# Identity matmuls ahead of the first q and k, and a new local order of every engine, in an eight-core image block

## The chip, the cores and the metric

The kernel runs on all 8 cores of one Trainium2 chip. Every core runs the same program on its own 32 of the 256 images, and no core waits for another. The metric is the device time of the slowest core in microseconds. TensorE (PE) is the matrix engine, and its weight loads are shown apart as PEld; VectorE is DVE, ScalarE is ACT, GpSimd is POOL, and SyncE (SP) issues the DMAs.

## The reference

The input is 256 images of 7x7 positions and 256 channels. With N = 49 tokens an image:

```python
x = x + proj(softmax(q k^T * hd**-0.5 + rpb) v) + b      # q,k,v from groupnorm(x); 16 heads, all 49 tokens
t = tokens(x)
t = t + softmax(causal(q k^T / sqrt(256))) v @ wo.T      # q,k,v from layernorm(t); one head
xf = layernorm(t)
w = softmax(top2(xf @ gate_W + gate_b))                  # 2 of 4 experts for each token
expert = LN(relu(LN(xf @ W1 + b1) * g1 + be1) @ W2 + b2) * g2 + be2
out = t + sum(w * expert[chosen]) + xf
```

All of it is computed in f32; W1 and the gate are applied as split products of a high and a low part.

## The kernel before

A core takes its images in four blocks of 8 (392 tokens). A block runs through stages: A is the groupnorm and the q, k and v of the first attention, B the first attention, C the second one, which stores its tokens to DRAM. Then tiles of 128 tokens are read back, three to a block, and pass the experts (stages D and E) and the store (F); a fifth, short block takes the last 32 tokens. Stage S is the set-up: loads, masks, and products of the weights. Blocks of different stages run interleaved.

Block 0 of stage A is cut into images 0 to 1 and 2 to 7 (`parts`, L70), so that an operation's index there counts parts: gn_square:0:0 and gn_square:0:1, then gn_square:1:0 for the whole block 1. q and k come in 128-column halves, so block 0 has qkv:0:0 to 0:7; q_out:0:0, 0:1 and k_out:0:0, 0:1 evict the small part, q_out:0:2, 0:3 and k_out:0:2, 0:3 the large one. k_out takes four ScalarE instructions, one for each of the four heads that share 64 partitions, the other three masked to zero (`head_mask`).

**What sets the order.** One list written out by hand, `SCHEDULE` (L131), names every operation as name:block:index. `run` (L602) goes through it for each engine and issues those operations that this engine has, so the list gives each engine's own order and nothing else; between engines only semaphores order (`Signal`, L100). SP's DMAs are in it too (load_w, load_xf, load_xt, load_t2, store_t2, store_out). An engine that waits holds everything behind it in its own list.

The list also hands out PSUM. Results of most matmuls go to a ring of six banks, `ring_ps`; `Ring` (L265) numbers the operations named in `IN_RING` in the order of the list, operation n takes bank n mod 6, and `take` (L752) lets TensorE wait until the result of operation n - 6 has been read. So a moved operation changes the banks, and with them what those behind it wait for. The scores of attention 1 have a tile of their own, `s_ps` (`scores`, L856), which `add_rpb` (DVE, L1604) empties pair by pair.

**Operations that the change and the prediction touch.** At the start: GpSimd writes the identity (`ident`, L1871). load_xf fetches a block's features; `gn_square` (ACT, L1151) and `gn_sums` (DVE, L1553 and L1556) take the sums of block and part, `gn_stat` (PE, L825) averages them over a group, `gn_scale` (DVE, L1594) writes the normalized `xn`, and `qkv` (PE, L837) multiplies it with two passes of 128 rows (CC = 2); `q_out` (L1164) and `k_out` (L1178) evict on ScalarE; `scores` (L871) needs both. In block 0, k_out:0:2 and 0:3 must be done before scores:0:1.

Further on: `shift` (L1949) and `scale_probs` (L1956) of the softmax and `residual_bias` (L1941) are GpSimd's, over a whole tile each; `gate_weights` (L1792) is a small VectorE operation. In the experts, `h1` (PE, L764 to L766) multiplies with W1, `h1_sq` (ACT) squares, `h1_rstd` (POOL, L1861) takes the root, `h1_scale` (ACT, L1347) scales, `turn_h` (PE, L1047) transposes, `h_out` (ACT, L1368) evicts, and `z` (PE, L1069 and L1075) multiplies with W2. `base` (POOL, L1988) starts the sum of a block in one of the two halves of `acc` and waits there until `store_out` of two blocks before has read it.

## Time and profile before

| | us |
|---|---|
| median of three runs (266.49 to 267.0) | 266.71 |
| the profiled execution: its own time | 266.71 |
| its span, on the slowest core (core 4) | 264.5 |
| spans of the eight cores | 262.6 to 264.5 |
| PE busy, core 4 | 245.5 (93%) |
| PEld busy | 200.6 (76%) |
| ACT busy | 201.5 (76%) |
| POOL busy | 188.3 (71%) |
| DVE busy | 186.7 (71%) |

The span runs from a core's first instruction to its last; the execution's own time also holds what lies around it. The page divides the span into 40 slices of 6.6 us; a digit is the busy share in tenths:

```profile
PE   0697999999999999999999999999999999899963
...
DVE  2648999999999999977973676627545534446871
ACT  4184867884985699999999767799689986995760
POOL 8906997587896499999884475863188465878792
PEclk9999999999999999999999999999999999999995
```

Slices 0 to 3 are the set-up and block 0's first stages; the last two are the short fifth block. From about 25 us the blocks run interleaved. A row of a timeline names the start and the busy time in us, the engine, the line, the operation, what it writes and reads, and the shape; in brackets stands the engine's idle time just before, and what ended it.

### The profile page before, as it was taken

Reading aid. Unit: us, or ns where it says so; the run is one execution under the profiler, and the core shown is the slowest. Engines: PE = TensorE matmul, PEld = TensorE weight load, DVE = VectorE, ACT = ScalarE, POOL = GpSimd, SP = SyncE. Lnnn points to the kernel's source line nnn. Section 1 sums busy time; section 2 is a strip of 40 time slices with the busy share of each in tenths; the row PEclk is TensorE's granted clock in tenths of the full one; section 3 lists DMA queues with packets and bytes.
Section 4 is the critical chain, followed back from the end, with each engine's and each line's share of the span. In section 5 each row is a group of like instructions: output and inputs, shape, how many; then the busy total and the mean of one; then the engine's idle time right before and its main releaser. Section 6 shows DMA issues by size and latency. Waiting matters only on the chain. (4 is left out here: it accounts for less than half of the span.)

```text
span 264.5 us, 6703 instructions; the slowest of 8 cores (262.6 to 264.5 us)
## 1 busy us (share of the span) xinstructions
PE 245.5 (93%) x2246; PEld 200.6 (76%) x2246; DVE 186.7 (71%) x494; ACT 201.5 (76%) x537; POOL 188.3 (71%) x200
## 2 busy tenths in 40 slices
PE   0697999999999999999999999999999999899963
...
DVE  2648999999999999977973676627545534446871
ACT  4184867884985699999999767799689986995760
POOL 8906997587896499999884475863188465878792
PEclk9999999999999999999999999999999999999995
...
GB/s 131 217 236 289 238 20 2 33 92 0 2 64 62 61 4 2 2 62 62 62 2 0 2 4 57 65 62 0 61 63 2 0 15 51 17 0 2 61 0 64
...
## 3 DMA queue, kind: packets, MB, share of 16 engines
...
q8 instruction: 18, 0.29, 0.5%
...
## 5 line engine op out<-in xcount | busy, mean ns | idle before, releaser
L1075 PE MATMUL ring_ps<-w,h 128*128 128x256 f32 x192 | 45.3, 379 | 0.0
L1075 PEld LDWEIGHTS ring_ps<-w,h 128*128 128x128 f32 x192 | 36.5, 190 | 5.1
L2016 POOL TENSOR_TENSOR acc<-acc,tmp 128x256 f32<-128x256 f32 x48 | 35.0, 729 | 5.3 <-issue 1.3
L1386 ACT ACTIVATE z_sq_out<-ring_ps,root_eps 128x256 bf16<-128x256 f32 x48 | 22.5, 477 | 12.0 <-PE ring_ps L1075 10.7
L1949 POOL TENSOR_TENSOR logit<-logit,lmax 128x784 f32<-128x784 f32 x16 | 25.7, 1607 | 7.0 <-DVE lmax L1615 6.8
L1861 POOL TENSOR_TENSOR z_r<-z_ss,minus_half 128x2 f32<-128x2 f32 (+1 forms) x25 | 17.4, 697 | 15.8 <-ACT z_sq_out L1386 15.6
L837 PE MATMUL ring_ps<-xn,wqkv 128*128 128x392 f32 (+2 forms) x80 | 26.9, 489 | 1.6 <-DVE xn L1594 1.6
L1956 POOL TENSOR_TENSOR prob<-prob,rden 128x784 f32<-128x784 f32 x16 | 26.0, 1629 | 2.6 <-DVE rden L1624 2.6
L1329 ACT ACTIVATE h_sq_out<-ring_ps,root_eps 128x256 bf16<-128x256 f32 x48 | 22.5, 480 | 4.4 <-PE ring_ps L766 3.6
L1861 POOL TENSOR_TENSOR h_r<-h_ss,minus_half 128x2 f32<-128x2 f32 (+1 forms) x25 | 17.3, 695 | 11.6 <-ACT h_sq_out L1329 11.5
L1861 POOL TENSOR_TENSOR ln_r<-ln_vpe,minus_half 98x1 f32<-98x1 f32 (+2 forms) x21 | 13.5, 650 | 13.0 <-DVE ln_vpe L1644 7.4
L1347 ACT ACTIVATE h_tok<-ring_ps,h_r 128x256 f32<-128x256 f32 x48 | 19.8, 479 | 3.6 <-POOL h_r L1861 3.4
L1178 ACT ACTIVATE k_sb<-ring_ps,k_b,head_mask 128x392 f32<-128x392 f32 (+2 forms) x40 | 21.1, 630 | 1.8 <-PE ring_ps L837 1.8
L837 PEld LDWEIGHTS ring_ps<-xn,wqkv 128*128 128x128 f32 x80 | 15.8, 230 | 7.8 <-DVE xn L1594 1.7
L1833 DVE SCALAR_TENSOR_TENSOR tmp<-ring_ps,z_s,g 128x256 f32<-128x256 f32 x48 | 21.0, 479 | 0.9
L1827 DVE TENSOR_TENSOR z_s<-z_r,g_w 128x2 f32<-128x2 f32 x24 | 8.6, 356 | 18.4 <-POOL z_r L1861 16.4
L764 PE MATMUL ring_ps<-w_hi,xe_h 128*128 128x512 f32 x48 | 20.8, 433 | 0.0
L1368 ACT ACTIVATE h<-ring_ps,be,g 128x384 f32<-128x384 f32 x32 | 20.2, 691 | 0.6 <-PE ring_ps L1047 0.6
L1203 ACT ACTIVATE prob<-logit 128x784 f32<-128x784 f32 x16 | 14.1, 888 | 6.4 <-POOL logit L1949 6.4
L766 PE MATMUL ring_ps<-w_hi,xe_l 128*128 128x512 f32 x48 | 18.9, 395 | 0.0
L765 PE MATMUL ring_ps<-w_lo,xe_h 128*128 128x512 f32 x48 | 18.9, 394 | 0.0
L1620 DVE TENSOR_REDUCE pden<-prob 128x16 f32<-128x784 f32 x16 | 15.3, 959 | 2.7 <-ACT prob L1203 2.7
...
## 6 DMA issues: line engine op xcount, KB each, us to landing
...
```

Of the source, the lines that this page charges most:

```text
L764: pe.matmul(to, w_hi(c), x_hi(c), start=(c == 0 and not begun), stop=False)
L837: mm = pe.matmul(to[:, 0:(images[1] - images[0]) * N], wqkv[:, c, o * P:(o + 1) * P], of_images(xn, images)[:, c, :], start=(c == 0), stop ...
L1075: mm = pe.matmul(to[:, e * C:(e + 1) * C], h[:, row, tok], w2[:, row, :], start=False, stop=(e == 1 and c == CC - 1))
L1178: last = act.activation(k_sb[:, c, images[0]:images[1], h, :], made.rearrange("p (i n) -> p i n", n=N), ACT.Identity, bias=k_b[:, c, h:h + ...
L1329: last = act.activation(h1_sq_out[:, e, :], bank(s, "h1", i)[:, e * C:(e + 1) * C], ACT.Square, bias=root_eps[:, 0:1], scale=C ** -0.5, ac ...
L1368: act.activation(h[:, k, 0:w], bank(s, "turn_h", k)[:, 0:w], ACT.Relu, bias=be1[:, k:k + 1], scale=g1[:, k:k + 1]).then_inc(h_relued.sem, 1)
L1386: last = act.activation(z_sq_out[:, e, :], bank(s, "z", i)[:, e * C:(e + 1) * C], ACT.Square, bias=root_eps[:, 0:1], scale=C ** -0.5, accu ...
L1833: dve.scalar_tensor_tensor(out=tmp[:, n % SLOTS, :], in0=bank(s, "z", i)[:, e * C:(e + 1) * C], scalar=z_s[:, i, e:e + 1], in1=g2[:, 2 * h ...
L1861: return pool.tensor_tensor(to, of, minus_half[0:of.shape[0], 0:n], ALU.pow)
L1949: pool.tensor_tensor(logit[:, p % 2, :, :], logit[:, p % 2, :, :], lmax[:, p % 2, :].unsqueeze(2).to_broadcast([P, HEADS, N]), ALU.subtrac ...
L1956: pool.tensor_tensor(prob[:, p % 2, :, 0:N], prob[:, p % 2, :, 0:N], rden[:, p % 2, :].unsqueeze(2).to_broadcast([P, HEADS, N]), ALU.mult) ...
L2016: pool.tensor_tensor(mine, mine, tmp[:, n % SLOTS, :], ALU.add).then_inc(combined.sem, 1)
```

## The change

`warm` is a new operation of TensorE in stage S. It waits for the identity and multiplies it with itself, f32, 128x128, into `s_ps`, whose first real use is scores:0:0, later in TensorE's own order; nothing reads these results. warm:0:0 issues four such matmuls ahead of gn_stat:0:0, warm:0:1 three between gn_stat:0:0 and gn_stat:0:1, and warm:0:2 six behind gn_stat:0:1, ahead of qkv:0:0.

The list is written anew. No other operation comes or goes, and no function other than `warm` and the dictionary that names it to `run` is touched; most operations move by one to a few places in their engine's order. In ScalarE's order q_out:0:1 now stands ahead of k_out:0:0, gn_square:1:0 ahead of q_out:0:3, and h_out:2:7 behind h1_sq:3:3, ahead of h1_scale:3:2 and two z_sq. In VectorE's, gn_scale:0:1 and tail_masks stand ahead of v_bias, and row_max:0:3 ahead of w1_center:0:0. In GpSimd's, w2_off:0:2 and 0:3 move from behind base:0:0 to the stage of ln1_rstd:1:3, scale_probs:3:0 behind h1_rstd:0:5, residual_bias:3:0 behind scale_probs:3:2, and h1_rstd:3:1 ahead of base:3:0. In TensorE's, scores:0:3 goes behind turn_probs:0:1, attend:0:0 ahead of turn_probs:0:2. In SP's, only load_xt:1:0 moves, ahead of load_xf:3:0. The opening of the list and the places named, before and after:

```diff
@@ -51,6 +51,7 @@
 TT = 3
+WARM = (4, 3, 6)
 SLOTS = 3
...
 SCHEDULE = """
-load_xf:0:0 load_xf:0:1 load_w:0:0 load_w:0:1 zero_ffn:0:0 gn_square:0:0 gn_sums:0:0 load_w:0:7 masks:0:0 load_w:0:2
-group_mean:0:0 zero_prob:0:0 gn_stat:0:0 gn_square:0:1 gn_sums:0:1 zero_e2:0:0 gn_moments:0:0 gn_stat:0:1
-gn_moments:0:1 gn_rstd:0:0 q_bias:0:0 gn_center:0:0 gn_rstd:0:1 gn_scale:0:0 k_bias:0:0 qkv:0:0 gn_center:0:1
-v_bias:0:0 qkv:0:1 load_xf:1:0 q_out:0:0 load_xt:0:0 zero_v:0:0 load_w:0:3 gn_scale:0:1 qkv:0:2 qkv:0:3 load_w:0:4
-k_out:0:0 gn_sums:1:0 qkv:0:4 q_out:0:1 k_out:0:1 qkv:0:5 q_out:0:2 qkv:0:6 q_out:0:3 load_w:0:5 gn_square:1:0 qkv:0:7
-k_out:0:2 v_bias_out:0:0 tail_masks:0:0 load_w:0:6 scores:0:0 k_out:0:3 proj_bias:0:0 residual_bias:0:0 gn_stat:1:0
-add_rpb:0:0 row_max:0:0 scores:0:1 shift:0:0 v:0:0 add_rpb:0:1 gn_moments:1:0 exp:0:0 row_max:0:1 scores:0:2
-sum_probs:0:0 y_product:0:0 shift:0:1 add_rpb:0:2 scale_probs:0:0 exp:0:1 v:0:1 row_max:0:2 y_hi:0:0 sum_probs:0:1
-v_place:0:0 shift:0:2 scores:0:3 gn_center:1:0 v_place:0:1 turn_probs:0:0 scale_probs:0:1 turn_probs:0:1 y_lo:0:0
...
-ln1_rstd:0:3 turn_xn1:0:1 v:1:1 gn_rstd:2:0 ln1_shift:0:2 ln1_shift:0:3 load_xf:3:0 ln1_norm:0:2 add_rpb:1:0
-load_xt:1:0 ln1_norm:0:3 b2_off:0:0 v_place:1:0 turn_xn1:0:2 turn_xn1:0:3 scores:1:1 row_max:1:0 v_place:1:1
...
-h1_rstd:0:0 sum1:1:0 h1_scale:0:0 h1_rstd:0:1 h1:0:3 t2:1:0 h1_sq:0:2 w2_off:0:2 t2:1:1 gate:0:0 w2_off:0:3 h1_sq:0:3
-store_t2:1:0 h1_rstd:0:2 h1_scale:0:1 h1:0:4 gate_copy:0:0 h1_rstd:0:3 h1_scale:0:2 gate_weights:0:0 scale_probs:3:0
...
-add_rpb:3:2 v:3:1 residual_bias:3:0 h1_scale:0:5 row_max:3:2 v_place:3:0 ln2_stats:1:0 scores:3:3 v_place:3:1
...
-gate_weights:3:0 z_sq:2:0 h_out:2:6 h1:3:2 z_rstd:2:0 h1_sq:3:1 combine:2:0 h1:3:3 base:3:0 h1_sq:3:2 acc_start:2:0
-turn_h:2:7 h1_sq:3:3 z:2:1 h1_rstd:3:1 load_t2:4:0 h1_rstd:3:2 h1_scale:3:1 h1_rstd:3:3 h1_scale:3:2 z:2:2 gather:2:0
-h1_scale:3:3 z_sq:2:1 turn_h:3:0 z_sq:2:2 z_rstd:2:1 turn_h:3:1 h1:3:4 h_out:2:7 combine:2:1 z_rstd:2:2 h_out:3:0
...
+load_xf:0:0 load_xf:0:1 load_w:0:0 warm:0:0 load_w:0:1 gn_square:0:0 gn_sums:0:0 zero_ffn:0:0 load_w:0:7 masks:0:0
+load_w:0:2 group_mean:0:0 zero_prob:0:0 gn_stat:0:0 warm:0:1 gn_square:0:1 gn_sums:0:1 zero_e2:0:0 gn_moments:0:0
+gn_stat:0:1 warm:0:2 gn_moments:0:1 gn_rstd:0:0 q_bias:0:0 gn_center:0:0 gn_rstd:0:1 gn_scale:0:0 k_bias:0:0 qkv:0:0
+gn_center:0:1 qkv:0:1 q_out:0:0 qkv:0:2 load_xf:1:0 q_out:0:1 load_xt:0:0 qkv:0:3 k_out:0:0 zero_v:0:0 gn_scale:0:1
+load_w:0:3 tail_masks:0:0 qkv:0:4 k_out:0:1 v_bias:0:0 qkv:0:5 load_w:0:4 q_out:0:2 gn_square:1:0 gn_sums:1:0 qkv:0:6
+q_out:0:3 qkv:0:7 k_out:0:2 v_bias_out:0:0 scores:0:0 proj_bias:0:0 k_out:0:3 load_w:0:5 residual_bias:0:0 gn_stat:1:0
+add_rpb:0:0 row_max:0:0 scores:0:1 load_w:0:6 shift:0:0 v:0:0 add_rpb:0:1 gn_moments:1:0 exp:0:0 row_max:0:1
+scores:0:2 sum_probs:0:0 y_product:0:0 shift:0:1 add_rpb:0:2 scale_probs:0:0 exp:0:1 v:0:1 row_max:0:2 y_hi:0:0
+sum_probs:0:1 v_place:0:0 shift:0:2 turn_probs:0:0 turn_probs:0:1 gn_center:1:0 v_place:0:1 scores:0:3 scale_probs:0:1
...
+b1_off:0:0 gn_stat:2:0 v:1:0 ln1_shift:0:1 residual:0:3 load_xt:1:0 ln1_norm:0:0 scores:1:0 gn_moments:2:0
...
+ln1_shift:0:2 ln1_shift:0:3 load_xf:3:0 xn1_out:0:0 add_rpb:1:0 xn1_out:0:1 ln1_norm:0:2 b2_off:0:0 scores:1:1
...
+add_rpb:2:2 ln1_rstd:1:3 ln1_norm:1:2 w2_off:0:2 ln1_shift:1:3 turn_xn1:1:2 xn1_lo:1:0 ln1_norm:1:3 scores:2:3
+row_max:2:2 w2_off:0:3 xn1_out:1:2 turn_xn1:1:3 xn1_lo:1:1 qkv:3:2 xn1_lo:1:2 xn1_out:1:3 shift:2:2 q_out:3:0
...
+h1_sq:0:5 h1_scale:0:4 h1_rstd:0:5 v:3:1 add_rpb:3:2 scale_probs:3:0 h1_scale:0:5 v_place:3:0 row_max:3:2
+scale_probs:3:1 scores:3:3 ln2_stats:1:0 v_place:3:1 turn_xn1:2:2 turn_probs:3:0 turn_xn1:2:3 xn1_out:2:2
...
+u:2:0 shift:3:3 h_out:0:0 sum_probs:3:2 h_out:0:1 turn_h:0:2 v1_out:2:0 u:2:1 scale_probs:3:2 u_out:2:0 h_out:0:2
+turn_h:0:3 attend:3:0 u_out:2:1 residual_bias:3:0 attend:3:1 exp:3:3 turn_h:0:4 v1:2:1 h_out:0:3 sum_probs:3:3
...
+h1:3:2 z_rstd:2:0 h_out:2:6 h1_rstd:3:1 h1:3:3 h1_scale:3:1 combine:2:0 base:3:0 h1_sq:3:2 be2_sum:2:0 turn_h:2:7
+h1_sq:3:3 acc_start:2:0 z:2:1 h1_rstd:3:2 load_t2:4:0 h_out:2:7 h1_rstd:3:3 h1_scale:3:2 gather:2:0 z:2:2 h1_scale:3:3
+z_sq:2:1 ln2_stats:4:0 turn_h:3:0 z_rstd:2:1 z_sq:2:2 turn_h:3:1 h1:3:4 ln2_rstd:4:0 h_out:3:0 z_rstd:2:2
...
-    **{n: "S" for n in "load_w masks tail_masks group_mean zero_v zero_prob zero_e2 zero_ffn q_bias k_bias v_bias v_bias_out proj_bias m_product m_hi m_lo "
+    **{n: "S" for n in "load_w warm masks tail_masks group_mean zero_v zero_prob zero_e2 zero_ffn q_bias k_bias v_bias v_bias_out proj_bias m_product m_hi m_lo "
...
+                def warm(s, i):
+                    pe.wait_ge(ident_ready, 1)
+                    for _ in range(WARM[i]):
+                        pe.matmul(s_ps[:, 0, 0:P], ident[:, :], ident[:, :], start=True, stop=True)
...
```

## Rows read from the trace of the kernel before

**Rows 1.** Busy time by windows, core 4: stretch, then busy us (xinstructions) PE to POOL, clock.
```profile
22.07:254.84 232.77, 230.57 (x2169) 189.66 (x2169) 172.43 (x459) 186.74 (x500) 169.86 (x170) 1.00 0.14 40
```

**Rows 2.** TensorE's timeline, cores 0, 4, 5: start, us; instruction; in brackets the idle time before.
```profile
20.83 0.89 PE L871 MATMUL s_ps<-k_sb,q_sb 64*64 64x196 f32 x16 [1.48 <-ACT k_sb L1178]
22.07 0.90 PE L871 MATMUL s_ps<-k_sb,q_sb 64*64 64x196 f32 x16 [1.44 <-ACT k_sb L1178]
22.64 0.85 PE L871 MATMUL s_ps<-k_sb,q_sb 64*64 64x196 f32 x13 [1.46 <-ACT k_sb L1178]
```

**Rows 3.** The gate's line L996, cores 0, 5: min/median/max ns, first to last start, us.
```profile
L996 PE MATMUL ring_ps<-gw,xe_h x6: 252/252/273, 121.0 to 122.1; 128*128 128x8 f32 x6
L996 PE MATMUL ring_ps<-gw,xe_h x6: 252/252/273, 122.8 to 124.0; 128*128 128x8 f32 x6
```

**Rows 4.** Span and mean granted clock of the cores.
```profile
core 0: 263.7 us, clock 0.992
core 4: 264.5 us, clock 0.988
core 5: 263.7 us, clock 0.991
```

**Rows 5.** TensorE's wait (sum, count, longest); VectorE, GpSimd at 127 us: core 0 (last: core 2).
```profile
PE s_ps L871 <- DVE logit L1604: 1.6, 1, 1.6
127.18 2.39 DVE L1792 TENSOR_TENSOR g_rows<-g_w,g_rows 128x12 fp32r<-128x12 f32 x1
127.18 2.35 POOL L1941 TENSOR_TENSOR xb<-xb,proj_b 98x1024 f32<-98x1024 f32 x1
...
128.67 0.17 DVE L1792 TENSOR_TENSOR g_rows<-g_w,g_rows 128x12 fp32r<-128x12 f32 x1
```

**Rows 6.** GpSimd's timeline near 221 us and TensorE's wait there, core 4.
```profile
221.74 1.81 POOL L1988 TENSOR_TENSOR acc<-xe,t_in 128x768 f32<-128x768 f32 x1 [2.60 <-DMA out<-acc]
...
PE ring_ps L1069 <- ACT h L1368: 0.9, 1, 0.9
```

**Rows 7.** ScalarE's timeline from 12 to 18 us, core 4.
```profile
12.51 1.41 ACT L1178 ACTIVATE k_sb<-ring_ps,k_b,head_mask 128x98 f32<-128x98 f32 x4 [1.36 <-PE ring_ps L837]
13.79 0.36 ACT L1164 ACTIVATE q_sb<-ring_ps,q_b 128x98 f32<-128x98 f32 x1
14.02 1.43 ACT L1178 ACTIVATE k_sb<-ring_ps,k_b,head_mask 128x98 f32<-128x98 f32 x4
...
16.66 0.51 ACT L1164 ACTIVATE q_sb<-ring_ps,q_b 128x294 f32<-128x294 f32 x1 [0.78 <-PE ring_ps L837]
17.07 0.84 ACT L1151 ACTIVATE gn_buf<-xf 128x784 f32<-128x784 f32 x1
17.81 4.01 ACT L1178 ACTIVATE k_sb<-ring_ps,k_b,head_mask 128x294 f32<-128x294 f32 x8
```

**Rows 8.** Weight loads of line L837 in two stretches, core 4.
```profile
L837 PEld LDWEIGHTS ring_ps<-xn,wqkv x17: 288/333/333, 9.6 to 13.0; 128*128 128x128 f32 x17
L837 PEld LDWEIGHTS ring_ps<-xn,wqkv x9: 190/190/191, 16.0 to 17.9; 128*128 128x128 f32 x9
```

**Rows 9.** Weight loads in the timeline, core 0 and then core 5.
```profile
13.36 3.50 PEld L837 LDWEIGHTS ring_ps<-xn,wqkv 128*128 128x128 f32 x14 [0.16 <-issue]
16.31 2.39 PEld L837 LDWEIGHTS ring_ps<-xn,wqkv 128*128 128x128 f32 x9 [0.15 <-issue]
```

**Rows 10.** TensorE's timeline from 5 to 10 us, core 4.
```profile
7.37 0.59 PE L825 MATMUL ring_ps<-gn_stats,group_mean 128*128 128x24 f32 x2 [1.42 <-DVE gn_stats L1556]
...
9.59 0.75 PE L837 MATMUL ring_ps<-xn,wqkv 128*128 128x98 f32 x2 [1.62 <-DVE xn L1594]
```

**Rows 11.** GpSimd's timeline from 2 us, core 4: the identity.
```profile
2.18 0.29 POOL L1871 TENSOR_SCALAR_AFFINE_SELECT ident<-ident 128x128 f32<-128x128 f32 x1 [0.24 <-POOL earlier L1869]
```

**Rows 12.** VectorE's first sums of block 1, core 4 and then core 5.
```profile
13.92 0.97 DVE L1553 TENSOR_REDUCE gn_stats<-xf 128x16 f32<-128x784 f32 x1 [1.86 <-DMA xf<-in_x_feat]
16.29 0.97 DVE L1553 TENSOR_REDUCE gn_stats<-xf 128x16 f32<-128x784 f32 x1 [4.03 <-DMA xf<-in_x_feat]
```

More of the change, by code:

```diff
@@ L157 @@
-p1_out:0:0 sum1:0:0 attend:1:1 shift:1:3 v1_out:0:1 qkv:2:2 gn_sums:3:0 o_out:1:0 o_out:1:1 exp:1:2 residual_bias:1:0
-exp:1:3 attend1:0:0 sum_probs:1:2 k_out:2:0 project:1:0 sum_probs:1:3 qkv:2:3 scale_probs:1:2 residual:1:0 attend1:0:1
-k_out:2:1 scale_probs:1:3 turn_probs:1:4 t2:0:0 project:1:1 t2:0:1 w2_off:0:0 turn_probs:1:5 probs_out:1:4
-residual:1:1 turn_probs:1:6 store_t2:0:0 w2_off:0:1 probs_out:1:5 turn_probs:1:7 probs_out:1:6 gn_stat:3:0 scores:2:0
-probs_out:1:7 gn_moments:3:0 ln1_rstd:1:0 w2_center:0:2 w1_sums:0:1 ln1_rstd:1:1 gn_rstd:3:0 w2_center:0:3 add_rpb:2:0
```

159 lines of the change are left out of this document (81 added, 78 removed).

## The prediction

> **What bounds the kernel now.** I read the stages first (busy time by windows), then TensorE's waits, then the same stretch on several cores. From 22.07 to 254.84 us TensorE is busy 230.57 of 232.77 us [rows 1]: the body is a stream of matmuls with hardly a hole, and a microsecond won ahead of it comes out at the end unless a new hole takes it. The cores show that this is so. The second score matmuls (scores:0:1) start at 20.83 us on core 0, 22.07 on core 4 and 22.64 on core 5 [rows 2], and 100 us later the gate's matmuls (L996) still start 1.8 us apart on cores 0 and 5 (121.0 and 122.8) [rows 3]. From scores:0:1 to the end core 5 takes 263.7 - 22.64 = 241.06 us, core 4 242.4 and core 0 242.9 [rows 2, 4]. The surplus over 241.06 is in two waits. On core 0 TensorE waits 1.6 us for add_rpb; on core 4 it waits 0.9 us for h_out, behind a store [rows 5, 6]. So a core's span is the start of scores:0:1, plus 241.06, plus its surplus. The slowest core is core 4 at 264.5 us; the execution's own time is 266.71, so 2.2 us lie around the span, and 266.71 is also the median of the three runs. I carry the 2.2 unchanged.
>
> **What sets scores:0:1.** It waits for ScalarE's k_out [rows 2]. On core 4 ScalarE starts k_out:0:0 at 12.51, which waited for TensorE. Then it runs with one hole, 0.78 us before q_out:0:3 at 16.66, then gn_square:1:0 at 17.07, then the eight instructions of k_out:0:2 and 0:3 from 17.81 [rows 7]. TensorE is slow here: of the 17 weight loads that start from 9.6 to 13.0, the median takes 333 ns, one pass each 3.4/16 = 0.213 us; the nine from 16.0 on take 190 ns [rows 8]. That is the step from 1.2 to 2.4 GHz, which comes at 13.4 us on core 0 (14 loads in 3.50 us from there) and 16.3 on core 5 [rows 9]; their q/k matmuls began at about 9.3 and 9.8. The granted clock reads 1.00 here, so it doesn't show the slow level at the start; the durations do. The rise came 4.1 and 6.5 us after the uninterrupted stream began.
>
> **The thirteen matmuls.** Each is f32 and so two passes of a 128x128 load, as gn_stat's is (x2 in its row) [rows 10]. At 0.213 us a pass the groups of 4, 3 and 6 take 1.70, 1.28 and 2.56 us. The first starts when the identity is there, 2.18 + 0.29 = 2.47 us [rows 11], and ends at 4.2. gn_stat:0:0 ended at 7.37 - 1.42 = 5.95 and, with the 0.59 us that gn_stat:0:1 takes, started at 5.36: the first group is free. The second starts behind its two passes, at 5.8, and ends at 7.1, ahead of gn_stat:0:1 at 7.37: free too, in the hole of 1.42 us in which TensorE waited for VectorE. The third starts at 7.37 + 0.43 = 7.80 and, if the clock is still low, ends at 10.36, where q/k could have started at 9.59 [rows 10]: 0.77 us late. With the clock up before, it would end in time. No row shows how a fast pass of this form runs; scaled by its weight load it is 0.213 x 190/333 = 0.122 us.
>
> **The earlier rise.** Now the uninterrupted stream starts at 7.37 (before it only pauses of some 0.3 us, back to 5.38). With lags of 4.1 and 6.5 us the rise comes at 11.5 to 13.9; counted from 5.38, at 9.5 to 11.9. I take 12.0, nearest to the later start, since the earlier one has pauses. Then q/k start at 10.36, 7.7 passes are slow, and pass 12, whose end releases k_out:0:0, starts at 12.0 + 3.3 x 0.122 = 12.4; with 0.5 us to its end and ScalarE's start (0.58 before: 12.51 against 9.59 + 11 x 0.213) k_out:0:0 starts at 12.9, not earlier than before. So the clock alone gives next to nothing through that instruction; the gain is behind it.
>
> The Trainium skill (TensorE: Matmul & The Clock Gate, Part 1) speaks against full value here: a die with three or more cores in dense matmuls is held at 13/16 of the clock, 1.95 GHz. By that rule a slow microsecond turned fast would give back 1 - 1.2/1.95 = 0.38 instead of 0.5. The granted clock from 22.07 to 254.84 is 1.00 on a kernel that uses all eight cores [rows 1], so the trace doesn't bear it out, and the sum goes by the row.
>
> **ScalarE's new order.** gn_square:1:0 goes ahead of q_out:0:3, and q_out:0:1 ahead of k_out:0:0. Before, from k_out:0:0 to k_out:0:2 it took 17.81 - 12.51 = 5.30 us; the hole of 0.78 is filled or gone, as q/k's second part now runs fast, and q_out:0:1's 0.23 (13.79 is its start, 14.02 the next one's) falls into the wait before. That leaves 4.29, and from k_out:0:2 to scores:0:1 22.07 - 17.81 = 4.26. So scores:0:1 starts at 12.9 + 4.29 + 4.26 = 21.45 on core 4, 0.6 us earlier. Ends: a rise at 9.5 lets k_out:0:0 start at 11.8 and gives -1.7; a rise at 13.9 gives -0.2. On core 5 the next block's load matters: gn_square:1:0 now stands ahead of three evictions, and its data is there at 13.92 on core 4 but 16.29 on core 5 [rows 12]. From there 0.74 + 0.41 + 4.26 us make scores:0:1 start no earlier than 21.70: 0.9 us less than 22.64, whatever the clock does. Core 0, whose rise was early before, can lose some 0.3 us by the late third group.
>
> **The body's order.** Every engine's list is changed by moves of one to a few places; a moved ring operation also changes which operation six places back it must wait for. One move meets a stall that I can price. On core 4 POOL's base:3:0 waited 2.60 us for the store of acc, ran 1.81, and only then came three h1_rstd [rows 6]; ScalarE's h_out:2:7, behind their h1_scale, made TensorE wait 0.9 us. Now h1_rstd:3:1 stands ahead of base:3:0, and h_out:2:7 ahead of h1_scale:3:2: h_out no longer stands behind the store, and what is late next, the other two h1_rstd, comes one step earlier than before. So -0.9 on core 4, bounds 0 and -1.3 (242.4 less 241.06). SP's only move puts load_xt:1:0 ahead of load_xf:3:0; both feed work of later blocks, so I cost it at nothing, and a late load would show as a DMA wait of gn_sums:3:0. The other moves I take as zero: TensorE's remaining idle in the body is what they could win (2.2 us in all [rows 1]); what they could lose is one collision like core 0's, 242.9 - 241.06 = 1.8 us.
>
> **Sum.** Core 4: 264.5 - 0.6 - 0.9 = 263.0. Core 5: 263.7 - 0.9 = 262.8. Core 0: 263.7 + 0.3 if its wait stays, 262.2 if it goes. The slowest of the eight counts; I take 263.1, between 262.8 and core 0's 264.0 and nearest to the two that agree. With 2.2 around it: **265.3 us**, 1.4 less.
>
> **Rivals.** (1) More: the new order also takes holes that I cost at zero, or the rise comes before q/k on every core. The first could win about 1 us of the 2.2; the second ends at core 5's load, 21.70 + 241.06 + 2.2 = 265.0. Together about 264.2. For it: the body's holes are at known places. Against it: core 5's load is late whatever TensorE does.
> (2) The lead is lost in the body. On core 0, at 127 us, a VectorE instruction of 12 elements (L1792) took 2.39 us, and on core 2 0.17; on core 0 POOL's residual_bias started at the same 127.18 and took 2.35 [rows 5]. Whichever of the two engines starts first makes the other wait for its whole instruction; on core 0 it cost the whole lead. All instants now shift, residual_bias:3:0 and the scale_probs move, and eight cores draw anew. One such hit of 1.8 us on a core at 262.2 to 263.0 gives 264.0 to 264.8, so 266.2 to 267.0: about no change. The Trainium skill (SBUF, SBUF: two separate sides) calls this an exclusive lock on the port pair that VectorE and GpSimd share, held for a whole instruction. By that rule the price here is POOL's instruction less the small one, 2.2 us, against the 1.6 to 1.8 that TensorE lost.
> (3) Slower: gn_square:1:0 ahead of q_out:0:3. It decides from the point where the block's load lands later than 16.66 on a core like core 4 (16.66 + 5.41 = 22.07); from there each microsecond of lateness is one of time. The landings differ by 2.4 us between cores 4 and 5; one that much beyond core 5's, at 18.7, makes scores:0:1 24.1 and the time 24.1 + 241.06 + 2.2 = 267.4. For it: it is a wait put ahead of three evictions. Against it: nothing delays the load's issue.
> (4) The identity matmuls don't move the rise. Then q/k are 0.77 us late at the slow pace, but gn_square:1:0 fits into ScalarE's hole and gives 0.74 back, so scores:0:1 stays near 22.0; with core 4's wait gone core 5 decides at about 263.7: 265.9.
>
> **Numbers.** Forecast 0.48, (1) 0.17, (2) 0.16, (3) 0.09, (4) 0.10. About 0.2% (0.53 us) is what a measurement of this kernel can tell from no change: faster is below 266.18, slower above 267.24. Faster: all of the forecast and (1), half of (4): 0.70. Same: most of (2), half of (4): 0.17. Slower: (3) and the tail of (2): 0.13. For 8 in 10 the range runs from 264.0 (rival 1, a little beyond) to 266.9 (nearly all of rival 2), leaving out (3); the forecast's own range is 264.7 to 266.1.
>
> **What would show it.** Right: weight loads of q/k at 190 ns from about 12 us on, q/k starting near 10.3; scores:0:1 at 21 to 21.7 on all cores and 241.1 us from there to the end; no wait for h_out behind base:3:0. Wrong: q/k loads at 333 ns past 14 us; a ScalarE wait for xf before gn_square:1:0 on the slowest core; a span from scores:0:1 to the end off 241.06 by over 0.7, with a TensorE wait that the trace before doesn't have.

## The result, and the profile after

The changed kernel takes 271.96 us (median of its runs), the kernel before 266.86 beside it: 1.0188 times as long, 95% interval 1.0136 to 1.0240, or 5 us slower. Some executions of every kernel take longer, with some cores at a lower clock; they are left out of every ratio here, e3, g3 and h4, where they were many, are given without a median, and h4's profile, which is one of them, isn't read. The profiled execution took 270.79 us, and every core is slower than before, not one unlucky one [rows 4]. Span and mean granted clock by core:

```profile
core 2: 268.6 us, clock 0.981
...
core 4: 267.8 us, clock 0.981
...
core 7: 266.9 us, clock 0.985
```

**Up to scores:0:1.** The first number to look for is the start of scores:0:1, TensorE's timeline on cores 2, 4 and 7 (start, duration, instruction, in brackets the idle time before):

```profile
22.58 1.51 PE L880 MATMUL s_ps<-k_sb,q_sb 64*64 64x196 f32 x16 [2.75 <-ACT k_sb L1187]
...
40.13 1.23 PE L846 MATMUL ring_ps<-xn,wqkv 128*128 128x392 f32 x3 [0.25 <-DVE xn L1603]
...
21.68 1.22 PE L880 MATMUL s_ps<-k_sb,q_sb 64*64 64x196 f32 x16 [2.40 <-ACT k_sb L1187]
...
21.30 0.89 PE L880 MATMUL s_ps<-k_sb,q_sb 64*64 64x196 f32 x16 [1.79 <-ACT k_sb L1187]
...
38.11 1.23 PE L846 MATMUL ring_ps<-xn,wqkv 128*128 128x392 f32 x3 [1.05 <-DVE xn L1603]
```

Core 4 comes to it at 21.68 where 22.07 stood [rows 2]: the opening works, a little; the latest core comes at 22.58, where it came at 22.64. But the hole ahead of it has grown from 1.44 us to 2.40 (1.79 to 2.75 over the cores): TensorE finishes q and k sooner and then waits for ScalarE's eight k_out instructions, which take the same 4 us as before. And the sixteen score matmuls behind the hole take 1.22 and 1.51 us where they took 0.9.

**The clock.** Why they are longer is in busy time by windows, core 2 and then core 7 (stretch, its length, busy us and instructions of PE, PEld, DVE, ACT and POOL, granted clock, DMA share, GB/s):

```profile
19.80:22.50 2.70, 0.03 (x1) 0.00 (x0) 1.77 (x2) 2.52 (x6) 2.70 (x2) 1.00 0.85 227
22.72:26.13 3.41, 3.41 (x36) 2.82 (x35) 1.82 (x6) 0.87 (x1) 0.60 (x1) 0.50 0.90 308
...
22.72:26.13 3.41, 3.41 (x48) 2.79 (x45) 3.27 (x9) 0.87 (x1) 1.31 (x2) 1.00 1.03 288
```

After the hole core 2 is granted 0.50 (1.2 of 2.4 GHz) for 3.41 us and gets 36 matmuls done, where core 7 at 1.00 gets 48. Seven of the eight cores fall so, behind holes of 1.97 to 2.75 us; core 7, with 1.79, doesn't. Before, no core's clock fell between its first rise and the tail.

**From scores:0:1 to the end.** 268.6 - 22.58 = 246.0 us on core 2, 267.8 - 21.68 = 246.1 on core 4, 266.9 - 21.30 = 245.6 on core 7: 4.6 to 5.1 more than the 241.06 of [rows 2, 4]. Core 7 loses as much without a fall, so the fall can't be the whole story. TensorE's waits on core 4 from 22 to 240 us (sum, count, longest):

```profile
PE s_ps L880 <- ACT k_sb L1187: 2.4, 1, 2.4
PE ring_ps L1056 <- DVE tmp L1842: 1.4, 1, 1.4
PE ring_ps L908 <- ACT prob_t L1220: 0.7, 1, 0.7
PE s_ps L880 <- DVE logit L1613: 0.4, 1, 0.4
```

The 0.9 us for h behind base:3:0 [rows 6] is gone. In its place stand 1.4 us for tmp, a bank of the ring that VectorE's combine has to empty. Lining up the same matmuls in core 6 of before (241.05 from scores:0:1 to the end) and core 4 of after gives where the lead goes: 2.5 us by 42 us, of which the fall is 1.7 (half of 3.41), then 0.5 at 104 us, 0.8 from 206 to 213 and 1.3 at 221 to 226. On core 7 the same places cost 1.5 (at 36 to 40), 0.5, 0.8 and 1.4.

**What the places have in common.** GpSimd and VectorE on core 7, and then on core 2, at the first of them:

```profile
33.78 1.50 POOL L1958 TENSOR_TENSOR logit<-logit,lmax 128x784 f32<-128x784 f32 x1
33.81 1.50 DVE L1472 TENSOR_SCALAR g_eq<-g_eq 128x4 f32<-128x4 f32 x1
...
35.81 1.50 POOL L1958 TENSOR_TENSOR logit<-logit,lmax 128x784 f32<-128x784 f32 x1
36.72 0.61 DVE L1472 TENSOR_SCALAR g_eq<-g_eq 128x4 f32<-128x4 f32 x1
```

w1_center:0:0 is an instruction of 4 elements. On core 7 it starts 30 ns after GpSimd's shift:0:3 and is held for the whole of it; gn_scale, behind it on VectorE, makes qkv:1:0 wait 1.05 us. On core 2, whose clock fell, VectorE's instruction comes 0.91 us behind GpSimd's and meets only its end: 0.61, and a wait of 0.25. The fall and the meeting thus pay into the same account, which is why core 7 is no faster. At 102 us it is ln2_shift:0:0, 3 elements, beside shift:2:3, on all eight cores. GpSimd, VectorE and TensorE on core 4:

```profile
102.98 1.51 POOL L1958 TENSOR_TENSOR logit<-logit,lmax 128x784 f32<-128x784 f32 x1
102.98 1.53 DVE L1730 SCALAR_TENSOR_TENSOR ln_b<-ln_mv,ln_r 128x3 f32<-128x3 f32 x1
...
106.56 0.73 PE L880 MATMUL s_ps<-k_sb,q_sb 64*64 64x196 f32 x12 [0.41 <-DVE logit L1613]
```

At 223 us it happens again (GpSimd, VectorE and TensorE on core 4):

```profile
223.28 1.83 POOL L1997 TENSOR_TENSOR acc<-xe,t_in 128x768 f32<-128x768 f32 x1
223.33 1.81 DVE L1836 TENSOR_TENSOR z_s<-z_r,g_w 128x2 f32<-128x2 f32 x1
226.10 0.55 PE L1056 MATMUL ring_ps<-ident,h_tok 128*128 128x128 f32 x3 [1.41 <-DVE tmp L1842]
```

combine:2:0's 2 elements start 50 ns behind base:3:0 and are held for 1.81 us (0.16 where nothing holds them), so the bank comes free late: that is the 1.41. On cores 0, 1, 2, 6 and 7 it is held for 1.68 to 1.70. On cores 3 and 5 it isn't held, and TensorE still waits 1.0 us for tmp, so the meeting is only part of this wait.

### The profile page after: what moved, and what is told of

Its sections match the earlier page's. It is cut to its first block and busy times, and to the rows that moved or that the text cites. A ratio compares the mean times of both kernels' runs of the same rounds, so it can differ in the third digit from the quotient of the medians.

```text
span 268.6 us, 6755 instructions; the slowest of 8 cores (266.5 to 268.6 us)
## 1 busy us (share of the span) xinstructions
PE 252.0 (94%) x2272; PEld 205.8 (77%) x2272; DVE 190.4 (71%) x494; ACT 201.3 (75%) x537; POOL 189.2 (70%) x200
## 5 line engine op out<-in xcount | busy, mean ns | idle before, releaser
L1958 POOL TENSOR_TENSOR logit<-logit,lmax 128x784 f32<-128x784 f32 x16 | 24.9, 1558 | 10.0 <-DVE lmax L1624 9.9
L1965 POOL TENSOR_TENSOR prob<-prob,rden 128x784 f32<-128x784 f32 x16 | 26.6, 1670 | 4.1 <-DVE rden L1633 4.0
L846 PE MATMUL ring_ps<-xn,wqkv 128*128 128x392 f32 (+2 forms) x80 | 24.4, 448 | 0.3 <-DVE xn L1603 0.3
L1836 DVE TENSOR_TENSOR z_s<-z_r,g_w 128x2 f32<-128x2 f32 x24 | 11.3, 470 | 17.7 <-POOL z_r L1870 16.5
L1870 POOL TENSOR_TENSOR ln_r<-ln_vpe,minus_half 98x1 f32<-98x1 f32 (+2 forms) x21 | 14.6, 699 | 9.3 <-DVE ln_vpe L1653 6.9
L846 PEld LDWEIGHTS ring_ps<-xn,wqkv 128*128 128x128 f32 x80 | 13.9, 201 | 5.8 <-issue 0.9
L1613 DVE TENSOR_TENSOR logit<-s_ps,rpb 128x784 f32<-128x784 f32 x16 | 15.3, 958 | 3.9 <-PE s_ps L880 2.9
```

Of the source, the lines that this page charges most:

```text
L846: mm = pe.matmul(to[:, 0:(images[1] - images[0]) * N], wqkv[:, c, o * P:(o + 1) * P], of_images(xn, images)[:, c, :], start=(c == 0), stop ...
L1870: return pool.tensor_tensor(to, of, minus_half[0:of.shape[0], 0:n], ALU.pow)
L1958: pool.tensor_tensor(logit[:, p % 2, :, :], logit[:, p % 2, :, :], lmax[:, p % 2, :].unsqueeze(2).to_broadcast([P, HEADS, N]), ALU.subtrac ...
L1965: pool.tensor_tensor(prob[:, p % 2, :, 0:N], prob[:, p % 2, :, 0:N], rden[:, p % 2, :].unsqueeze(2).to_broadcast([P, HEADS, N]), ALU.mult) ...
```

## The experiments

Each kernel is the kernel before or after with pieces of the other's list. In what was expected, C stands for the clock's fall behind the opening's hole, B for a loss made by the new order of the body, P for the port: the meetings of small VectorE instructions with long GpSimd ones; Q is P's rival in each run.

### Opening, body, and the hole

e1_open_new: the new list with its thirteen matmuls up to row_max:0:1, the old order from there.

```diff
-SCHEDULE: before
+SCHEDULE: after up to row_max:0:1, then before
```

> The identity matmuls and the new list up to row_max:0:1 (the operations around the second score matmuls, scores:0:1); everything behind it in the old order. Theory C (the loss is the fall of TensorE's clock in the longer hole ahead of scores:0:1, 3.41 us at half clock on seven of eight cores, some 1.6 us): the fall is here too, so 22.6 + 241.1 + 1.6 + 2.2 = 267.5 us, 0.7 above before, and the clock's records show the fall. Theory B (the loss is made by the new order of the body, some 3 us behind scores:0:1): the body is the old one, so about 266 us, no slower than before, whatever the clock does.

270.13 us, ratio 1.0124 (1.0087 to 1.0162). The clock fell on seven cores. The opening by itself makes the kernel slower, and the cores show by what. Cores 4 and 5, where the clock fell and TensorE's later waits are those of core 6 of before, take 242.5 to 242.6 us from scores:0:1 to the end, 1.5 more than 241.05. On core 6 the clock didn't fall, and it takes 242.4. There combine:2:0 met base:3:0, though the body is the old one (GpSimd, VectorE, TensorE):

```profile
219.32 1.85 POOL L1996 TENSOR_TENSOR acc<-xe,t_in 128x768 f32<-128x768 f32 x1 [0.57 <-DMA out<-acc]
219.46 1.73 DVE L1835 TENSOR_TENSOR z_s<-z_r,g_w 128x2 f32<-128x2 f32 x1
...
222.15 0.55 PE L1055 MATMUL ring_ps<-ident,h_tok 128*128 128x128 f32 x3 [1.24 <-DVE tmp L1841]
```

Cores 3 and 7 have this meeting too, with a wait of 1.2 us; no core of before has it. base:3:0 starts when the store lets it, so a body that comes at another time can meet it without any move of its own.

e2_body_new: the other half, without the matmuls.

```diff
-SCHEDULE: before
+SCHEDULE: before up to row_max:0:1, then after
```

> No identity matmuls, the old list up to row_max:0:1, everything behind it in the new order. Theory C: no fall of the clock, so about before, 266.7 us. Theory B: the second part's loss stays, 4.8 us between scores:0:1 and the end less the 1.6 of the clock: 22.6 + 241.1 + 3.2 + 2.2 = 269.1 us, with TensorE's waits at 106 us (add_rpb, 0.6), 208 (h_out, 0.35) and 224 or 232 (DVE's read of a ring bank, 1.4) as in the changed kernel.

270.40 us, ratio 1.0155 (1.0132 to 1.0177). No clock fell, the hole is the old one (1.44 to 1.49), and all eight cores take 244.7 to 245.8 from scores:0:1 to the end. On core 6 of both, scores:0:1 starts at 21.52, and the spans are 266.8 and 262.6: the new order of the body costs 4.2 us. TensorE's waits on core 6 of e2, from 22 to 240 us:

```profile
PE ring_ps L844 <- DVE xn L1601: 1.0, 1, 1.0
PE ring_ps L1054 <- DVE tmp L1840: 1.0, 1, 1.0
PE ring_ps L906 <- ACT prob_t L1218: 0.7, 1, 0.7
PE s_ps L878 <- DVE logit L1611: 0.4, 1, 0.4
```

On core 6 of before the same view has only prob_t (0.6) and logit (0.2). Here base:3:0 waits for the store, and the tmp bank is late for that reason and not by a meeting: the new order has no slack there either way.

e4_order_only: the whole new list without the matmuls.

```diff
-warm:0:0 ... warm:0:1 ... warm:0:2
```

> The changed kernel's whole order without its thirteen identity matmuls. Theory C: the clock rises at 14 to 17 us as before, the hole ahead of scores:0:1 stays short, no fall: 266 to 267 us. Theory B: the body's loss stays: about 269 us, near the run with the body alone; the identity matmuls are worth under 1 us either way.

270.50 us, ratio 1.0163 (1.0120 to 1.0205), no fall: the same as e2.

e5_hole_filled: the kernel after, with eight more identity matmuls behind gn_stat:1:0, into the bank that v:0:0 takes next, so that TensorE has work in the hole.

```diff
-WARM = (4, 3, 6)
+WARM = (4, 3, 6, 8)
-... gn_stat:1:0 add_rpb:0:0 ...
+... gn_stat:1:0 warm:0:3 add_rpb:0:0 ...
```

> The changed kernel with eight more identity matmuls between gn_stat:1:0 and scores:0:1, into the bank that v:0:0 takes next, some 2 us of TensorE in the hole. Theory C: no fall of the clock on any core, and the time goes down by the fall's price, 1.6 us against the changed kernel (about 270 instead of 271.5). Theory B, with the rival that VectorE's work sets the pace up to qkv:1:0: the clock doesn't fall either, but TensorE then waits longer for xn (1.05 instead of 0.25 us, as on core 7 of the changed kernel), so at most 0.8 us is won.

271.51 us, ratio 1.0189 (1.0143 to 1.0234). The fall at the hole is gone on all eight cores, and nothing is won in the time. Seven cores take 243.8 to 245.8 us from scores:0:1 to the end, against 245.6 to 246.4 in after, so a part is won there. What stays is the meeting at 34 us (1.43 to 1.50 us on five cores) and the others, as on core 7 of after. Core 2, which sets the profiled time, takes 249.0: it has the longest of the stalls told in the last section. The fall alone isn't the cause of the slowdown.

### Which moves of the body

f1_undo_row_max: e2 with w1_center:0:0 ahead of row_max:0:3 again.

```diff
-... exp:0:2 row_max:0:3 attend:0:0 m_hi:0:0 w1_center:0:0 turn_probs:0:2 ...
+... exp:0:2 w1_center:0:0 row_max:0:3 attend:0:0 m_hi:0:0 turn_probs:0:2 ...
```

> The run with the new order of the body alone, with one move taken back: w1_center:0:0 again ahead of row_max:0:3 in VectorE's order. Theory P (the small 128x4 instruction of w1_center meets GpSimd's shift:0:3 and is held for its 1.50 us, and TensorE then waits 1.0 to 1.2 us for xn at qkv:1:0): the small instruction takes 0.17 us again, the wait at qkv:1:0 goes, and the time falls by 1.0 to 1.2 us, to about 269.3. Theory Q (the order of the body costs through many small waits, and a wait taken away comes back at the next): within 0.4 us of the body alone, 270.4.

268.86 us, ratio 1.0085 (1.0063 to 1.0106): this one move gives 0.7% back, 1.9 us. The cores take 243.5 to 244.4 from scores:0:1 to the end, some 1.2 us less than in e2, as P expected.

e7_mid_new: the new order only from row_max:0:1 to base:2:0.

```diff
-SCHEDULE: before
+SCHEDULE: before up to row_max:0:1, after up to base:2:0, then before
```

> The new order only from behind row_max:0:1 to base:2:0 (23 to some 190 us), the old one before and after. Theory P: what is lost behind 190 us (0.8 us near 208, where VectorE's gate_weights:2:0 takes 3.66 instead of 2.76 us and h1_scale comes late; 1.2 to 1.4 us near 232, a TensorE wait for combine) goes with the new end: 270.4 - 2.0 = 268.4 us. Theory Q: the loss stays at 269.5 or more.

269.11 us, ratio 1.0089 (1.0065 to 1.0113). Against e2 the new order from base:2:0 on costs 0.66%, 1.8 us.

f5_base_move: the kernel before, with the two moves that the prediction priced, h1_rstd:3:1 ahead of base:3:0 and h_out:2:7 ahead of h1_scale:3:2.

```diff
-... h1:3:3 base:3:0 ... z:2:1 h1_rstd:3:1 load_t2:4:0 ... h1_rstd:3:3 h1_scale:3:2 ... h1:3:4 h_out:2:7 ...
+... h1:3:3 h1_rstd:3:1 base:3:0 ... z:2:1 load_t2:4:0 ... h1_rstd:3:3 h_out:2:7 h1_scale:3:2 ... h1:3:4 ...
```

> The kernel before with the one body move that the prediction priced: h1_rstd:3:1 ahead of base:3:0 and h_out:2:7 ahead of h1_scale:3:2, all else as before. The prediction's step: 0.9 us less on a core like core 4 (the wait for h_out), nothing on a core without that wait, so up to 0.9 us less in all, 265.6 to 266.5. Theory P: what the store holds back is late in another place, h1_scale:3:2, z_sq:2:1, then combine:2:1 and a TensorE wait for a ring bank of 1.2 to 1.4 us on every core: 267.5 us.

266.23 us, ratio 0.9985 (0.9963 to 1.0008), no difference that the interval shows. But the cores show the step: all of them take 240.8 to 241.3 from scores:0:1 to the end, where before it was 241.0 to 242.9, and core 4's waits no longer have the one for h [rows 6]:

```profile
PE ring_ps L907 <- ACT prob_t L1219: 0.6, 1, 0.6
PE s_ps L879 <- DVE logit L1612: 0.2, 1, 0.2
```

f4_one_move: the kernel before, with row_max:0:3 ahead of w1_center:0:0.

```diff
-... exp:0:2 w1_center:0:0 ... attend:0:0 row_max:0:3 probs_out:0:2 ...
+... exp:0:2 row_max:0:3 w1_center:0:0 ... attend:0:0 probs_out:0:2 ...
```

> The kernel before with one move alone: row_max:0:3 one place earlier in VectorE's order, ahead of w1_center:0:0; no identity matmuls. Theory P: w1_center's 128x4 instruction meets shift:0:3 as in the changed kernel, gn_scale:1:0 and qkv:1:0 come 1.0 to 1.2 us later on every core: 267.6 us. Theory Q: one place alone does nothing that can be measured, 266.5.

267.05 us, ratio 1.0016 (0.9998 to 1.0034): the expectation of P missed. On seven cores the small instruction took 0.17 to 0.23 us. Core 0, VectorE and GpSimd; qkv:1:0 then starts without a wait at 36.62:

```profile
33.64 0.17 DVE L1471 TENSOR_SCALAR g_eq<-g_eq 128x4 f32<-128x4 f32 x1
33.82 1.51 POOL L1957 TENSOR_TENSOR logit<-logit,lmax 128x784 f32<-128x784 f32 x1
```

It comes 0.18 us ahead of shift:0:3, so it is not this move alone. In the new list scores:0:3 also stands behind turn_probs:0:1, which puts row_max:0:3, and what follows it on VectorE, a little later.

g4_two_moves: f4 with that move as well.

```diff
-... shift:0:2 scores:0:3 gn_center:1:0 ... turn_probs:0:1 y_lo:0:0 ...
+... shift:0:2 gn_center:1:0 ... turn_probs:0:1 scores:0:3 y_lo:0:0 ...
```

> The kernel before with two moves: row_max:0:3 ahead of w1_center:0:0 on VectorE, as in the run with one move, and scores:0:3 behind turn_probs:0:1 on TensorE. Theory P, with the phase now seen (with one move the 128x4 instruction starts some 0.2 us before GpSimd's shift:0:3 and is not held; scores:0:3 at its new place makes add_rpb:0:3 and all behind it 0.2 us later): now it starts just behind shift:0:3, takes 1.50 us, qkv:1:0 waits 1.0 to 1.2 us for xn, and from scores:0:1 to the end it is 242.2 to 242.6 us instead of 241.2: about 267.5 to 268. Theory Q: as the one move, 267.0.

268.42 us, ratio 1.0067 (1.0042 to 1.0093). All eight cores are held. Core 0:

```profile
33.60 1.50 POOL L1957 TENSOR_TENSOR logit<-logit,lmax 128x784 f32<-128x784 f32 x1
33.63 1.50 DVE L1471 TENSOR_SCALAR g_eq<-g_eq 128x4 f32<-128x4 f32 x1
...
37.93 0.57 PE L845 MATMUL ring_ps<-xn,wqkv 128*128 128x392 f32 x1 [1.05 <-DVE xn L1602]
```

Counted from scores:0:1 (21.33 in f4, 21.11 here) GpSimd's shift:0:3 starts at 12.49 in both; the small instruction starts at 12.31 in f4 and at 12.52 here. These 0.2 us decide over the instruction's 1.5 us and the 1.05 that TensorE then waits. The first move alone cost nothing that its interval shows; the second wasn't run alone.

### The other places, and undoing them

f3_mid_undone: e7 with w1_center:0:0 ahead again, and ln2_shift:0:0 moved from ahead of shift:2:3 to behind sum_probs:2:2.

```diff
+... exp:0:2 w1_center:0:0 row_max:0:3 ...
-... exp:2:2 ln2_shift:0:0 shift:2:3 ... sum_probs:2:2 probs_out:2:2 ...
+... exp:2:2 shift:2:3 ... sum_probs:2:2 ln2_shift:0:0 probs_out:2:2 ...
```

> The new order from row_max:0:1 to base:2:0 alone (269.1 before), with two moves taken back: w1_center:0:0 again ahead of row_max:0:3, and ln2_shift:0:0 again behind sum_probs:2:2. Theory P: both small VectorE instructions (128x4 at 34 us, 128x3 at 102 us, held for 1.5 us each) are short again, TensorE's wait of 0.6 us for add_rpb at 104 us goes too: 1.2 and 0.5 us less, 267.4. Theory Q: one of the two holds only, or others take their place: 268 or more.

268.50 us, ratio 1.0060 (1.0039 to 1.0081), less gained than expected: ln2_shift left one meeting and ran into another, held 1.98 us on core 3, and TensorE waited 1.59.

h1_two_undone: e2 with w1_center:0:0 ahead, and ln2_shift:0:0 ahead of mask1:1:0 instead.

```diff
-... turn_probs:2:1 mask1:1:0 ... exp:2:2 ln2_shift:0:0 shift:2:3 ...
+... turn_probs:2:1 ln2_shift:0:0 mask1:1:0 ... exp:2:2 shift:2:3 ...
```

> The new order of the body alone (1.0155 times before), with two moves mended: w1_center:0:0 again ahead of row_max:0:3 (that run was 1.0085 times before), and ln2_shift:0:0 ahead of mask1:1:0 on VectorE, so that its 128x3 instruction starts about 1 us ahead of GpSimd's shift:2:3 and not beside it. Theory P: it takes 0.16 instead of 1.5 us, TensorE's wait of 0.6 us for add_rpb near 104 us goes, and the ratio falls by 0.6 / 266.8 = 0.002, to 1.006. Theory Q: another wait takes its place, 1.008 or more.

270.11 us, ratio 1.0123 (1.0098 to 1.0149): worse than f1, which is a miss again, and the clearest sight of the mechanism. Core 6:

```profile
98.18 2.37 POOL L1948 TENSOR_TENSOR xb<-xb,proj_b 98x1024 f32<-98x1024 f32 x1
99.44 2.58 DVE L1728 SCALAR_TENSOR_TENSOR ln_b<-ln_mv,ln_r 128x3 f32<-128x3 f32 x1
100.50 1.51 POOL L1956 TENSOR_TENSOR logit<-logit,lmax 128x784 f32<-128x784 f32 x1
...
105.15 0.56 PE L878 MATMUL s_ps<-k_sb,q_sb 64*64 64x196 f32 x8 [1.45 <-DVE logit L1611]
```

Three elements were held from 99.44 to 102.02, through the rest of one GpSimd instruction and the whole of the next (it ends at 102.01). e2 had it at 102.08, held 1.53.

h2_three_undone: h1, and the old order from base:2:0 on with f5's two moves.

```diff
-SCHEDULE: h1
+SCHEDULE: h1 up to base:2:0, then f5_base_move
```

> The same two mended moves, and behind base:2:0 the old order with h1_rstd:3:1 and h_out:2:7 moved (the run with that move alone was 0.9985 times before). Theory P: what the body's new order lost is held in these three places, so 241.0 to 241.6 us from scores:0:1 to the end and 0.999 to 1.002 times before. Theory Q: some 1 us is lost in places that are not found, 1.004 or more.

267.74 us, ratio 1.0043 (1.0026 to 1.0061): the old end gives 0.8% back. What is left over 241.05, some 1.5 us, is h1's wait at 105 us.

k1_body_repaired: h2 with ln2_shift:0:0 behind sum_probs:2:2, and residual_bias:2:0, GpSimd's 2.37 us, put earlier, ahead of scale_probs:2:1.

```diff
-... ln2_stats:0:0 scale_probs:2:1 ... score1:1:0 residual_bias:2:0 row_max:2:3 ...
-... turn_probs:2:1 ln2_shift:0:0 mask1:1:0 ... sum_probs:2:2 probs_out:2:2 ...
+... ln2_stats:0:0 residual_bias:2:0 scale_probs:2:1 ... score1:1:0 row_max:2:3 ...
+... turn_probs:2:1 mask1:1:0 ... sum_probs:2:2 ln2_shift:0:0 probs_out:2:2 ...
```

> As the run with three places mended (1.0043 times before, 242.6 us from scores:0:1 to the end), but the place at 102 us mended in another way: ln2_shift:0:0 again behind sum_probs:2:2, and residual_bias:2:0 again ahead of scale_probs:2:1 on GpSimd, so that no long GpSimd instruction runs where the 128x3 instruction starts. Theory P: it takes under 0.3 us (2.58 in that run), TensorE's wait of 1.67 us for add_rpb near 105 us goes, 241.0 to 241.3 us from scores:0:1 to the end, and 0.997 to 1.001 times before. Theory Q: another meeting takes its place, 242 us or more and 1.003 or more.

267.54 us, ratio 1.0011 (0.9988 to 1.0035), no difference from before that the interval shows. P's step holds in part only. The cores take 241.8 to 242.4 us from scores:0:1 to the end, not 241.0 to 241.3, and f5, whose two moves this run has too, takes 240.8 to 241.3: some 1 us of the new order is left on every core. ln2_shift now takes 0.25 us on core 6, at 102.98, but another meeting took its place. GpSimd's scale_probs:2:1, which residual_bias:2:0 now precedes, holds gate_bias (on cores 1 to 4) or w1_bias (on the others) for 1.3 to 1.4 us, and TensorE still waits 0.6 us at 105 us, where it waited 0.43 in e2. GpSimd and VectorE on core 4:

```profile
97.32 2.58 POOL L1963 TENSOR_TENSOR prob<-prob,rden 128x784 f32<-128x784 f32 x1
98.44 1.55 DVE L1510 TENSOR_TENSOR g_gt<-g_gt,g_eq 128x4 f32<-128x4 f32 x2
```

The second row is gate_bias, two instructions of 4 elements; in e2 they take 0.22 us together. So of the body's 1.55% two parts are shown by undoing them: the meeting at 34 us (f1) and the order behind base:2:0 (h2), to which, by their place, the 0.8 us at 206 to 213 belong. The third, at 102 us, was never undone: h1 shows that a longer hold there makes a longer wait (2.58 and 1.45 us on core 6, against 1.53 and 0.43 in e2), and each repair ran into another meeting.

### The opening alone

e3_warm_only: the kernel before, with the thirteen matmuls put in.

```diff
+... warm:0:0 gn_stat:0:0 warm:0:1 ... gn_stat:0:1 warm:0:2 gn_moments:0:1 ...
```

> The kernel before with the thirteen identity matmuls alone, every other order as before. The prediction's step (an earlier rise of the clock, little through k_out:0:0, nothing lost behind): 266.0 to 266.5 us. Theory C: scores:0:1 comes at 21 to 22 us, the hole ahead of it grows to 2 us and more, the clock falls for 3.41 us on most cores and takes 1.2 us, so 267 to 268. As in the run with the new opening, most cores then end 242.4 or more after scores:0:1.

Ratio 1.0086 (1.0046 to 1.0127). The matmuls alone move the rise forward (core 4: up at 6.58, scores:0:1 at 19.81) and bring the fall on five of eight cores (core 7: granted 0.50 from 22.43 to 25.84).

h4_open_filled_old: e1 with e5's eight matmuls in the hole.

```diff
-SCHEDULE: e1
+SCHEDULE: e1 with warm:0:3 behind gn_stat:1:0
```

> The new opening with its identity matmuls on the old body (1.0124 times before), with eight more identity matmuls in the hole ahead of scores:0:1 and nothing else. Theory C: no fall of the clock on nearly all cores, 1.2 to 1.6 us less, 1.006 to 1.008. Rival: the fall's price is taken up by slack, and the loss of the opening comes from late features of block 1 and from the store that base:3:0 waits for on the slowest core; then 1.010 or more.

Ratio 1.0072 (1.0043 to 1.0101) against e1's 1.0124: the fall costs 0.5%, 1.4 us, on the old body. The two intervals overlap a little; the 1.5 us that cores 4 and 5 of e1 lose agree with it.

g3_open_filled: the new opening, the hole filled, the old body with f5's moves.

```diff
-SCHEDULE: h4
+SCHEDULE: h4 with the two moves of f5_base_move
```

> The kernel before with three parts: the new opening with its identity matmuls, eight more of them in the hole ahead of scores:0:1, and the move of h1_rstd:3:1 and h_out:2:7. No fall of the clock, so from scores:0:1 to the end 240.9 us on every core, as in the run with that move alone. With scores:0:1 at 20 to 22.7 us (22.7 where block 1's features land as late as 17.3): 265 to 266 us, 0 to 1 below before. If the opening has a loss of its own besides the fall, 267 or more.

Ratio 1.0025 (0.9991 to 1.0058), no difference. No fall at the hole and cores at 261.2 to 264.2; the lead that some cores had (scores:0:1 from 20.14 on) was given back at 203 us, where TensorE waited 0.5 to 0.8 us for a tmp bank on four of them. None waits for tmp near 221 us, as three cores of e1 do.

h3_after_mended: the kernel after with the hole filled, h1's two moves and h2's end.

```diff
-SCHEDULE: h2
+SCHEDULE: h2 with the opening of e5_hole_filled
```

> The changed kernel with its opening and its thirteen identity matmuls, eight more in the hole ahead of scores:0:1, the same two mended moves, and the old order behind base:2:0 with h1_rstd:3:1 and h_out:2:7 moved. Theory P: fall of the clock and body's loss are both gone, so it comes down from 1.0188 to what the opening with filled hole gave on the old body, 1.000 to 1.004 times before. Theory Q: 1.006 or more.

269.48 us, ratio 1.0099 (1.0062 to 1.0135), more than P expected: no fall, 242.6 to 244.5 from scores:0:1 to the end, and two cores with the stall told in the last section.

k2_after_repaired: k1's body behind the new, filled opening.

```diff
-SCHEDULE: k1_body_repaired
+SCHEDULE: k1_body_repaired with the opening of e5_hole_filled
```

> The same body with the changed kernel's opening, its thirteen identity matmuls and eight more in the hole ahead of scores:0:1. Theory P: 0.997 to 1.003 times before; where TensorE comes to the third and fourth score matmuls (28 to 31 us) before the 16 KB packet of its instructions has been fetched, it waits up to 2 us without a semaphore, on some of the cores, and these set the slowest core. Theory Q: 1.006 or more on all cores.

270.02 us, ratio 1.0100 (1.0062 to 1.0137), short of what P expected. Six cores take 241.8 to 242.7 from scores:0:1 to the end; core 0 takes 244.3 and core 2 245.6, because the clock fell there again, at 204 and 208 us, behind a wait of 0.6 and 0.7 us for a tmp bank. All eight still have k1's wait of 0.6 us near 105 us. The slowest core counts. No version tried beats the kernel before by more than can be measured; f5 comes nearest.

## Why the prediction was wrong, step by step

**What bounds the kernel: held.** A core's end follows its scores:0:1, and the body is a stream with hardly a hole; e2 and before on core 6 show how each new hole comes out at the end.

**The earlier rise and ScalarE's order: held, with errors that cancel.** On core 4 the rise was set at 12.0 and came at 11.88, k_out:0:0 was set at 12.9, scores:0:1 at 21.45:

```profile
12.86 2.70 ACT L1187 ACTIVATE k_sb<-ring_ps,k_b,head_mask 128x98 f32<-128x98 f32 x8
...
17.42 4.01 ACT L1187 ACTIVATE k_sb<-ring_ps,k_b,head_mask 128x294 f32<-128x294 f32 x8
```

17.42 + 4.26 is the measured 21.68. Mis-sized was the matmul: TensorE's timeline on core 4 gives 2.07/8 = 0.26 us a pass in the first group and 2.91/12 = 0.24 in the third, not 0.213.

```profile
2.53 2.07 PE L824 MATMUL s_ps<-ident 128*128 128x128 f32 x8 [2.53 <-POOL ident L1880]
...
8.14 2.91 PE L824 MATMUL s_ps<-ident 128*128 128x128 f32 x12
```

So q and k start at 10.84 instead of 10.36, and that k_out:0:0 still came within 0.04 us is luck. The stretch from k_out:0:0 to k_out:0:2, set at 4.29 us, took 17.42 - 12.86 = 4.56; with a start 0.04 early that makes the 0.23 by which scores:0:1 came later than 21.45. On the cores it came at 20.73 to 22.58, not at 21 to 21.7 on all.

**What was not asked of the opening.** The sum carried scores:0:1 forward and did not ask what the hole ahead of it would become. With q and k done earlier and ScalarE's eight instructions unchanged, the hole must grow by the difference; it grew by a microsecond, and the clock fell behind it. No rival had that. It costs 1.4 us (h4 against e1; 1.5 on cores 4 and 5 of e1), which is the opening's gain and more. Nor did the sum ask where an earlier body would meet base:3:0: three cores of e1 and four of e3 wait 1.2 to 1.3 us for tmp behind that meeting.

**base:3:0 and h_out: held, where the rest is old.** f5 shows it: 240.8 to 241.3 on all cores. In the changed kernel the wait for h is exchanged for one of 1.0 to 1.4 us for tmp, with combine:2:0 held by base:3:0 on six of eight cores.

**"The other moves I take as zero": this is the step that failed.** It allowed one collision of 1.8 us on one core, rival (2), for about no change. The mechanism was right and its reach was wrong. At 34 and 102 us the meetings came on every core of the changed kernel, because the eight cores run nearly the same instants relative to scores:0:1 (in g4 all eight are held, in f4 one, and that one's clock had fallen). A draw for each core, as the rival had it, would have left some cores free; near 223 us, where GpSimd's start hangs on a store, two were. And not all of the loss is meetings: in e2 every core waits 0.8 to 1.0 us for tmp though nothing holds combine:2:0. So 241.06, carried unchanged, is what missed: e2 puts it at 244.7 to 245.8 with only the body's order changed. Undoing the one move of row_max:0:3 gives back 1.9 us by the ratio, 1.2 by the cores (f1), the old order behind base:2:0 with f5's moves 2.1 (h2 against h1).

The Trainium skill (SBUF — State Buffer, SBUF: two separate sides) has the shared port pair as a lock that whichever engine starts first keeps for its whole instruction. The traces agree: 33.63 + 1.50 in g4 ends 0.03 us behind GpSimd's 33.60 + 1.50.

**Rival (3), the late load: seen, not decisive.** On core 2 gn_square:1:0 waited for xf:

```profile
17.17 0.86 ACT L1160 ACTIVATE gn_buf<-xf 128x784 f32<-128x784 f32 x1 [0.67 <-DMA xf<-in_x_feat]
```

17.17 + 5.41 = 22.58, exactly where scores:0:1 started. It made core 2 the slowest, by 0.8 us over core 4. Rivals (1) and (4) didn't occur.

**How the parts add.** The opening alone costs 1.24%, the body alone 1.55%, both 1.88%. They share a part of it: a core that has fallen comes to the meeting at 34 us late enough to be held 0.6 us instead of 1.5, and TensorE waits 0.25 there instead of 1.05. That is 0.8 of the 2.4 us; where the rest overlaps isn't shown. h4, with the hole filled and the old body, is still 0.7% slower than before, while g3, with f5's two moves in addition, isn't. The meeting of combine:2:0 with base:3:0, which cores of e1 and e3 show and none of g3, is the likely reason; for h4 itself it isn't shown.
